# Three phases joined in one program, token mixing before the matmul, and slots laid out anew

## What was changed

The three phases become generators, one per engine, and one block runs them woven together: `JOIN_B` says after which steps c of phase a an engine takes how many steps of phase b, `JOIN_D` the same for phases b and d. Phase b's constants are loaded and folded during phase a, its first slots run in phase a's last steps, and phase d's constants are loaded during phase b. The buffers that phase b needs early have memory of their own; the other buffers and the PSUM banks share memory with phase a's, guarded by waits on phase a's semaphores. Phase d reads the updated weights from phase b's on-chip buffers. In phase a, token mixing moves ahead of the matmul: ScalarE makes four scaled copies of the transposed activations (mu and 1-mu, for k and for r, the latter shifted by one token), GpSimd adds them in pairs, and TensorE multiplies once by each weight. The order of the slots on all engines is new, and phase b's closing updates are reordered.

```diff
@@ phase_a, sync
         def load(b):
             wait(sp, "x1", b - UX)
+            wait(sp, "stats", b - 4, per=2 * NT)
...
             if on(c - 3):
                 max_rows_out(c - 3)
+            if on(c - 1):
+                gather(c - 1)
             if on(c + 2):
                 load_next(c + 2)
             if on(c - 3):
                 max_rows_in(c - 3)
-            if on(c - 1):
-                gather(c - 1)
@@ phase_a, tensor
         def ffn_kr(b):
-            wait(pe, "fzT", b)
+            wait(pe, "mixed", b, per=2)
...
-            for back in range(2):
-                nc.tensor.matmul(psA[:, 0:T], wk_t[:, back, :], FZT[:, b % 2, 1 - back:1 - back + T], start=(back == 0), stop=(back == 1))
-            for t in range(NT):
-                for back in range(2):
-                    at = t * P + 1 - back
-                    mm = nc.tensor.matmul(psA[:, T + t * P:T + (t + 1) * P], FZT[:, b % 2, at:at + P], wr_t[:, back, :], start=(back == 0), stop=(back == 1))
+            nc.tensor.matmul(psA[:, 0:T], wk_t[:], FX[:, 1, :], start=True, stop=True)
+            for t in range(NT):
+                mm = nc.tensor.matmul(psA[:, T + t * P:T + (t + 1) * P], FX[:, 0, t * P:(t + 1) * P], wr_t[:], start=True, stop=True)
             mm.then_inc(S["kr_ps"], 1)
...
-                if p == 1:
                     if on(c - 3):
                         max_t(c - 3)
+                if p == 1:
                     if on(c):
                         centre(c)
                 if p == 2:
+                    if on(c - 5):
+                        out_t(c - 5)
                     if on(c - 4):
                         pv(c - 4, 0)
                 if p == 3:
                     if on(c):
                         var(c)
-                    if on(c - 5):
-                        out_t(c - 5)
                     if on(c - 6):
                         fz_t(c - 6)
+                    if on(c - 5):
+                        on_t(c - 5)
                 if p == 4:
+                    if on(c - 4):
+                        pv(c - 4, 1)
+                    if on(c + 1):
+                        z_t(c + 1)
+                if p == 5:
                     if on(c - 6):
                         ffn_kr(c - 6)
-                if p == 5:
-                    if on(c - 4):
-                        pv(c - 4, 1)
-                    if on(c - 5):
-                        on_t(c - 5)
-                    if on(c + 1):
-                        z_t(c + 1)
@@ phase_a, scalar
         def fz_t(b):
...
             wait(act, "fzT_ps", b)
-            wait(act, "kr_ps", b - 2)
-            nc.scalar.activation(FZT[:, b % 2, 1:1 + T], psB[:, 0:T], ACT.Copy).then_inc(S["fzT"], 1)
+            wait(act, "mixed", b - 1, per=2)
+            for i in (1, 0):
+                nc.scalar.activation(FC[:, i, :], psB[:, 0:T], ACT.Copy, scale=vecs[:, 4 + i:5 + i]).then_inc(S["fzT"], 1)
+                nc.scalar.activation(FP[:, i, 1:T], psB[:, 0:T - 1], ACT.Copy, scale=past[:, i:i + 1]).then_inc(S["fzT"], 1)
...
                 if p == 0:
+                    if on(c - 3):
+                        max_parts(c - 3)
+                if p == 1:
                     if on(c - 5):
                         ot(c - 5, 1)
-                if p == 1:
-                    if on(c - 3):
-                        max_parts(c - 3)
...
-                if p == 4:
+                if p == 6:
                     if on(c - 6):
                         ffn_kr(c - 6)
@@ phase_a, gpsimd
+        def mix(b):
+            wait(pool, "fzT", b, per=4)
+            wait(pool, "kr_ps", b - 1)
+            for i in (1, 0):
+                nc.gpsimd.tensor_tensor(FX[:, i, :], FC[:, i, :], FP[:, i, :], ALU.add).then_inc(S["mixed"], 1)
@@ phase_b, vector: moved behind the last product of phase a
+        yield -6
+        dve.wait_ge(A["pv_ps"], NG * B)
+        nc.vector.memset(XT[:], 1.0).then_inc(S["zeros"], 1)
...
+        yield -5
@@ phase_b, sync
         def load(b):
             wait_s(sp, "z", b - 3)
+            sp.wait_ge(A["x2_out"][(b - 1) % 2], 16 * ((b - 1) // 2 + 1))
@@ phase_b, tensor, the end
+        pe.wait_ge(S["upd"], 1)
+        nc.tensor.matmul(psZ[:], fold[:], W1N[:], start=True, stop=True).then_inc(S["ends"], 1)
         wait_t(pe, "db1", TILES - 1)
...
@@ phase_d, tensor
-        pe.wait_ge(const_in, 16 * len(CONSTS))
+        yield -1
+        pe.wait_ge(const_in, B + 16 * len(CONSTS))
+        pe.wait_ge(M["upd"], 4)
@@ build
+JOIN_B = {12: 1, 13: 1, 14: 1, 15: 1, 16: 1, 17: 1, 18: 1, 19: 1, 34: 1, 36: 3, 37: 2}
+JOIN_D = {20: 1}
+
+
+def weave(a, b, d):
+
+    for c in a:
+        for _ in range(JOIN_B.get(c, 0)):
+            next(b)
+    for s in b:
+        for _ in range(JOIN_D.get(s, 0)):
+            next(d)
+    for _ in d:
+        pass
+
+
 def build(nc, dram, B):
-    for phase in (phase_a, phase_b, phase_d):
-        held = []
-        with phase(nc, dram, B, held):
-            pass
-
-        nc.clear_and_free_semaphores(held)
-        nc.all_engine_barrier()
+    held = []
+    fixed_ctx, fixed = fixed_b(nc)
+    a_sems, a = phase_a(nc, dram, B, held)
+    b_ctx, memory, b = phase_b(nc, dram, B, held, fixed, a_sems)
+    d_ctx, d = phase_d(nc, dram, B, a_sems, memory)
+    with nc.Block() as block:
+        @block.sync
+        def _(sp):
+            weave(a[0](sp), b[0](sp), d[0](sp))
...
```

More of the change, by code:

```diff
@@ L35, with fixed_b, sb @@
 KEYS = PM + P
+def fixed_b(nc):
+    ctx = ExitStack()
+    NB = 4
+    def sb(name, shape, dt=F32):
+        return ctx.enter_context(nc.sbuf_tensor("b_" + name, shape, dt))
+    ident, identb = sb("ident", [P, P]), sb("identb", [P, P], BF16)
+    wq_t, wk_t, wv_t, wo_t = (sb(n, [P, P]) for n in ("wq_t", "wk_t", "wv_t", "wo_t"))
+    w1_t, w2 = sb("w1_t", [P, HID]), sb("w2", [P, HID])
+    w2_t = sb("w2_t", [P, NC, P])
+    b1row, sel, fold, corner = sb("b1row", [P, HID]), sb("sel", [P, P]), sb("fold", [P, P]), sb("corner", [P, P])
+    w1f, wf = sb("w1f", [P, HID]), sb("wf", [P, 3, P])
+    maskb = sb("maskb", [P, 2, NB * P], BF16)
+    b1col, b2col = sb("b1col", [P, NC]), sb("b2col", [P, 1])
+    alpha, theta = sb("alpha", [P, 1]), sb("theta", [P, 1])
+    keep, step_w, step_b = sb("keep", [P, 1]), sb("step_w", [P, 1]), sb("step_b", [P, 1])
+    ones_c = sb("ones_c", [P, 1])
+    mhalf = sb("mhalf", [P, NT])
+    idle = sb("idle", [P, 1])
+    X = sb("X", [P, 3, NT, P])
+    st6, mv, rs = sb("st6", [P, NT, 6]), sb("mv", [P, NT, 2]), sb("rs", [P, NT])
+    Z = sb("Z", [P, UN, NT, P])
+    return ctx, (ident, identb, wq_t, wk_t, wv_t, wo_t, w1_t, w2, w2_t, b1row, sel, fold, corner, w1f, wf, maskb, b1col, b2col, alpha, theta, keep, step_w, step_b, ones_c, mhalf, idle, X, st6, mv, rs, Z)
 def phase_a(nc, dram, B, held):
@@ L115, in steps @@
             body(c)
+            yield c
     def on(b):
@@ L216, in body, with tensor @@
                 store(c - 6)
[L218 to L223, removed]
+        yield from steps(body)
+    def tensor(pe):
         def bias_columns():
@@ L283, in z_t @@
             wait(pe, "z", b)
-            wait(pe, "fzT", b - 7)
+            wait(pe, "fzT", b - 7, per=4)
             if 1 <= b < 7:
@@ L451, in _, with scalar @@
         bias_columns()
-        steps(body)
-    @block.scalar
-    def _(act):
+        yield from steps(body)
+    def scalar(act):
         for dst, src in ACT_CONSTS:
@@ L574, in body, with vector @@
                         proj_v(c + 1)
-        steps(body)
-    @block.vector
-    def _(dve):
+        yield from steps(body)
+    def vector(dve):
         def clear_values(u):
@@ L758, in body, with gpsimd @@
                     clear_values(p)
-        steps(body)
-    @block.gpsimd
-    def _(pool):
+        yield from steps(body)
+    def gpsimd(pool):
         nc.gpsimd.memset(expo[:, 0:4], -0.5).then_inc(S["prep"], 1)
@@ L866, in body, with phase_b @@
                 x_bias(c)
+            if on(c - 6):
+                kact(c - 6)
+                x2(c - 6)
+            if on(c):
                 qk_parts(c)
[L868 to L876, removed]
+        yield from steps(body)
+    S["x2_out"] = x2_out
+    return S, (sync, tensor, scalar, vector, gpsimd)
+def phase_b(nc, dram, B, held, fixed, A):
+    ctx, banks = ExitStack(), ExitStack()
     N = B + 1
@@ L884, in ps @@
     def ps(name, shape):
[L885 to L896, removed]
-    wpm = sb("wpm", [P, P])
[L898 to L904, removed]
+        return banks.enter_context(nc.psum_tensor("b_" + name, shape, F32))
+    (ident, identb, wq_t, wk_t, wv_t, wo_t, w1_t, w2, w2_t, b1row, sel, fold, corner, w1f, wf, maskb, b1col, b2col, alpha, theta, keep, step_w, step_b, ones_c, mhalf, idle, X, st6, mv, rs, Z) = fixed
+    wpm = sb("wpm", [P, P])
     XT, XT0 = sb("XT", [P, UN, T]), sb("XT0", [P, PM + T])
@@ L920, in phase_b @@
     B1N, B2N = sb("B1N", [P, NC]), sb("B2N", [P, 1])
```

(86 more changed lines are left out.)

233 lines of the change are left out of this document (129 added, 104 removed).

## What the kernel has to compute

```python
x = x + attn_a(_ln0(x))      # phase a
x = x + ffn(_ln0(x))         # phase a
x = x + attn_b(_ln0(x))      # phases b and d
x = x + ffn(_ln0(x))         # phase d

def attn_a(x):               # 16 heads of 8
    q, k, v = _ln(x) @ q_w + q_b, ...
    q, k = rotary(q, x), rotary(k, x)          # radius = clip((x @ rh_w + rh_b) / 100, 0.5, 2)
    scores = _ln(q) @ _ln(k).T / sqrt(8)
    return softmax(scores) @ v @ out_w + out_b

def attn_b(x):               # 4 heads, window 64, 64 memory tokens in front
    x_in = concatenate([mem, x], axis=1)
    out_swa = sliding_window_attention(x_in)
    # loss: 0.5 * sum((mlp(x_in) - out_swa) ** 2) over all 32 sequences
    grads = grad(loss)(w1, b1, w2, b2)
    upd = (1 - alpha) * p - theta * g           # each of w1, b1, w2, b2
    out_mem = mlp(upd, x_in)
    return sigmoid(out_swa @ lin1.T) * out_swa + sigmoid(out_mem @ lin2.T) * out_mem   # memory tokens dropped

def ffn(x):
    x_prev = shift x by one token (0 for the first)
    xr = mu_r * x + (1 - mu_r) * x_prev
    xk = mu_k * x + (1 - mu_k) * x_prev
    return sigmoid(xr @ W_r.T) * (relu(xk @ W_k.T) ** 2 @ W_v.T)
```

## Where the time went without the edit

| what | us |
| --- | --- |
| median of 3 runs | 1560.99 |
| lowest, highest | 1552.26, 1565.27 |
| profiled execution | 1551.38 |
| its span | 1549.6 |

### Profiler output for the unedited kernel

How to read it: one execution, slowest core, us unless ns; L and a number is a source line. 1 busy time by engine, 2 the same in 40 slices (tenths; PEclk the granted TensorE clock), 3 DMA queues, 4 the chain that set the end, 5 groups by cost and what they waited for, 6 DMA issues and landing times. The chain is left out here.

```text
span 1549.6 us, 32924 instructions
## 1 busy us (share of the span) xinstructions
PE 1370.4 (88%) x10627; PEld 913.1 (59%) x10690; DVE 1140.3 (74%) x2898; ACT 915.5 (59%) x2490; POOL 452.7 (29%) x753
## 2 busy tenths in 40 slices
PE   4689999999999999883799999999999997699997
PEld 3345555555555555442566666666666664588886
DVE  5778888888888888732577777777777775378886
ACT  2267777777777777670456555555655552355553
POOL 4335545555555555321001000000100000133222
PEclk8689999999999999996899999999999999799998
DMA  2221222222222222202001000100100000332321
GB/s 70 67 68 53 72 70 75 74 74 74 75 67 75 75 75 71 66 10 62 17 22 32 22 22 22 32 22 22 32 21 22 22 21 21 87 87 84 86 83 39
DMA packets 103261, 80.89 MB, mean 52 GB/s; under 512 B 14436, under 2 KB 95780, under 8 KB 103092
## 3 DMA queue, kind: packets, MB, share of 16 engines
q1 hardware_dynamic: 102244, 78.63, 17.8%
q10 hardware_dynamic: 848, 0.15, 0.1%
HBM read 50.42 MB, written 28.31 MB: 51 GB/s over the span
## 5 line engine op out<-in xcount | busy, mean ns | idle before, releaser
L610 DVE TENSOR_REDUCE a_MX<-a_psS 128x4 f32<-128x1024 f32 x256 | 312.5, 1221 | 71.2 <-PE a_psS L244 71.2
L470 ACT ACTIVATE a_PT<-a_psE 128x512 f32<-128x512 f32 x512 | 278.2, 598 | 74.4 <-PE a_psE L257 71.0
L244 PE MATMUL a_psS<-a_KS,a_QS 48*128 48x256 f16 x1024 | 104.2, 283 | 52.9 <-DVE a_MX L610 37.0
L271 PE MATMUL a_psV<-a_PT,a_VX 128*32 128x256 f32 x2048 | 139.8, 391 | 0.5 <-ACT a_PT L470 0.5
L1437 POOL TENSOR_TENSOR b_SWB<-b_b2col,b_SW 128x128 f32<-128x128 f32 x65 | 26.3, 404 | 316.8 <-ACT b_SW L1188 316.8
L1216 ACT ACTIVATE b_HT<-b_psR 128x512 f32<-128x512 f32 x65 | 38.8, 597 | 121.0 <-PE b_psR L1070 121.0
L244 PEld LDWEIGHTS a_psS<-a_KS,a_QS 48*128 48x128 bf16 x1024 | 30.0, 95 | 135.8 <-DVE a_MX L610 62.5
L257 PE MATMUL a_psE<-a_QS,a_KS 50*128 50x256 bf16 x1024 | 100.0, 273 | 5.1 <-ACT a_PT L470 5.0
L1311 DVE SCALAR_TENSOR_TENSOR b_DZ<-b_U,b_psD 128x512 f32<-128x512 f32 x65 | 44.7, 688 | 80.7 <-PE b_psD L1032 79.1
L1222 ACT ACTIVATE b_PR<-b_psL,b_mx 128x128 f32<-128x128 f32 x260 | 92.4, 365 | 5.9 <-DVE b_mx L1335 5.9
L1057 PE MATMUL b_psL<-b_KT,b_QT 128*128 128x128 f32 x520 | 69.3, 277 | 23.4 <-issue 18.7
(11 more groups left out here) (275 smaller groups left out, 3461.6 us busy)
## 6 DMA issues: line engine op xcount, KB each, us to landing
a_KS<-kparts SPq DMA_DIRECT2D x64, 192.0 KB
a_QS<-qparts SPq DMA_DIRECT2D x128, 96.0 KB
qparts<-a_QP SPq DMA_DIRECT2D x64, 96.0 KB, 2.2
a_X<-x_in SPq DMA_DIRECT2D x32, 128.0 KB, 2.7
kparts<-a_KP SPq DMA_DIRECT2D x64, 64.0 KB, 2.1
x<-a_X SPq DMA_DIRECT2D x32, 128.0 KB, 2.1
b_X<-x SPq DMA_DIRECT2D x32, 128.0 KB, 2.3
zT<-b_XT SPq DMA_DIRECT2D x32, 128.0 KB, 1.7
```

The lines of the kernel that those rows point to most:

```text
L244: mm = nc.tensor.matmul(psS[:, s, t, :], QS[rows, b % UK, p, t * P:(t + 1) * P], KS[rows, b % UK, p, :], start=True, stop=True)
L271: mm = nc.tensor.matmul(psV[32 * h:32 * h + 32, 0:T], VX[:, b % UV, kt, at:at + 32], PT[:, gg, kt, h, :], start=(gg == 0 and kt == 0), sto ...
L470: nc.scalar.activation(PT[:, g % 2, :, h + s, :], psE[s][:], ACT.Exp).then_inc(S["exp"], 1)
L610: nc.vector.reduce_max(MX[:, b % 2, :].rearrange("q (s n) -> q s n", s=2)[:, :, 2 * p:2 * p + 2], psS[:], AX.X).then_inc(S["max"], 1)
```

## A guess before measuring

TensorE was taken to bound the steady first phase, busy 371.45 of 400 us. Savings of 35 us (steps), 30 us (first joint) and 21 us (second joint), 86 us off 1552 to 1565 us, gave 1470 us, range 1443 to 1500 us.

## Timing with the edit

New time over old: 0.9634, so faster.

| | us |
| --- | --- |
| before, median of 4 runs | 1557.87 (1552.26 to 1565.27) |
| after, median of 4 runs | 1500.88 (1500.11 to 1503.43) |
| ratio | 0.9634, 95% interval 0.9588 to 0.9681 |
| span of the profiled execution | 1501.7, was 1549.6 |

The kernel is faster by 3.7%. The forecast was 1470 us with a range of 1443 to 1500 us; the measured 1500.88 us lies 0.9 us above it. Of the 86 us that were forecast to go, 57 went by the medians and 48 by the two profiled executions: the one before (1551.38 us) was faster than all four runs of its kernel, the one after (1503.43 us) the slowest of its four.

A forecast was written before the change was run, and what follows sets the result against it.

The forecast's parts named there:

- the joint between the second and third phase: From last weight gradient to third phase's first matmul, 25.5 us: only update, fold and copy stay, about 4 us; 21 us go.
- the joint between the first and second phase: From the last product with the values to the second phase's first transpose, 41 us apart: 30 us go.
- 35 us from a shorter step: First phase: a step falls from 20.0 to about 18.9 us, 1.1 us less, over 32 steps.
- TensorE losing 1.1 us of matmuls: First phase: half the mixing matmuls for k and r go, taking TensorE from 18.6 to 17.5 us a step.
- some idle time would stay: First phase: TensorE and VectorE, at 17.5 and 17.3 us, wait for each other through the score banks; step about 18.9 us.
- The forecast's way to the other side: First phase: ScalarE's four passes delay exponentials, a step grows 2.6 us, kernel 1590 us; chance of slower 0.03.
- The restart at the full clock: Third phase's start: the clock, at half speed in the gap before it, should cost the restart less; no size given.
- The order of the first phase's engines: Steady step: TensorE 17.5 us level with VectorE 17.3 us, ScalarE third at 15.0 plus 1.2 us, GpSimd off the path.

## Review

### Why the prediction was right in direction and too large

The kernel went from 1557.87 to 1500.88 us, ratio 0.9634 (0.9588 to 0.9681). In the two profiled executions, 48 us apart, it got faster at three places. About 20 us came from the first phase's steady steps, chiefly because TensorE no longer waits there for a transfer, the gather of the next keys and queries. Another 20 us came from the joint between the second and third phase, where the barrier and the trip of the weights through DRAM are gone. About 7.5 us net came from the joint between the first and second phase. The forecast said 35, 21 and 30.

**The step that failed first: the joint between first and second phase, 30 us forecast, 7.5 us measured.** The gap from the last product with the values to the second phase's first transpose did close, from 41.0 to 16.5 us; the forecast had left 11 us of it. But the forecast priced only the gap and put its surroundings at nothing. The first phase's tail in front of it (from the last sequence's ZT copy, ScalarE's copy of its transposed activations, to the last product with the values) grew by 7.8 us, and the second phase's first slot behind it by 9.3 us: 17.0 of the 24.5 us were given back, and from that ZT copy to the second phase's first logits the time went from 132.4 to 124.9 us.

The tail grew because the fold of the second phase's weights (matmuls that work a mean and a bias into them once) was put between two tail steps, where ScalarE's exponentials set the pace and had to wait 8.07 us; without the fold's matmuls the tail was 5.4 us shorter. The new mixing's longer chain has its part too: with the old mixing put back the tail was 3.3 us shorter. The first slot grew because VectorE's memsets stand in front of the first phase's last sequence, and that sequence's work, at a granted clock of 0.50, stands in front of the second phase's query copy on ScalarE. This second part is read from the order in the trace and was not tried by itself. Weaving as a whole still pays: with every phase's program run to its end first, the kernel took 1518.78 us, and the same stretch 137.4 us.

**The second: 35 us from a shorter step, taken over 32 steps; 19.8 us measured.** The steady step came out at 18.99 us, against 18.9 us forecast. The start was misread: 20 copies in 400 us were taken as a step of 20.0 us, but the mean over 24 steps was 19.86 us. And the gain was applied to all 32 sequences, while only some 24 steps are steady. 24 x 0.87 = 21 us is what was there to gain; the filling of the pipeline took 1.1 us longer, which leaves the 19.8 us up to the last ZT copy.

**The reason given for the shorter step was wrong, so that its length was met is luck.** The forecast credited it to TensorE losing 1.1 us of matmuls. With the old mixing put back into the new kernel the step was 19.18 us (19.25 us in the mean) and the kernel took 1502.26 us, ratio 0.9615, the same as with the new mixing within the intervals. So the new mixing gives 0.2 to 0.3 us a step and nothing to the kernel that can be told from zero. Most of the gain was a wait that the forecast never named: SyncE had to wait for the row maxima, 5 us a step, before it could issue the gather, and TensorE waited for that gather in 400 us for 16.8 us ahead of weight loads and 11.0 us ahead of matmuls (the two overlap in part), which made steps of 19.6 to 22.1 us among those of 19.3 us. The kernel before with only this gather issued first had a mean step of 19.33 us and was 16.7 us faster, ratio 0.9894.

The 0.87 us can be followed through the runs: 19.86 us before, 19.33 us with the gather issued first, 19.25 us with the new slots and the old mixing, 18.99 us with everything. That is 0.53 us for the gather, 0.08 us for the rest of the slots and 0.26 us for the mixing, in this order; in the old slots the same mixing cost 4 us. In the kernel after, SyncE's wait for the row maxima is 35.0 us in 400 us, not 101.6 us, and the gather's place in SyncE's program no longer matters: issued late again there, it left the step at 18.98 us.

**Why fewer matmuls were worth so little.** The mixing matmuls took 0.9 us a step less (2.0 and 1.1 us), TensorE was busy 0.6 us less, and the step was 0.26 us shorter than with the old mixing in the same slots. TensorE's idle time grew by about 0.4 us a step, and one wait that is not there with the old mixing is as long: once a step its matmuls wait 0.42 us for exponentials that ScalarE starts only behind its four mixing passes. This is read from the traces; no run takes the passes out. The other candidate, that GpSimd's additions slow VectorE, was tried: with the additions cut down, VectorE had 0.7 us a step less to do, and the step shrank by 0.06 us while VectorE's waits for scores rose from 6.8 to 21.1 us in 400 us. The forecast said that some idle time would stay, and let the whole 1.1 us through all the same.

**The forecast's way to the other side was nearly right about the mixing.** It had ScalarE's four passes in one slot delay the exponentials and lengthen the step by 2.6 us. With the new mixing alone in the old slots the step was 23.9 us, 4 us longer, and the kernel took 1673.13 us, ratio 1.0781. The wait was TensorE's, 3.4 us a step for passes and additions together ahead of the mixing matmuls, and the clock fell behind it. In the changed kernel the new order puts 3.6 us between the transpose and those matmuls (414.78 and 418.42 us in one step), and of the forecast's delay of the exponentials the 0.42 us stay. So the new slots were needed for the new mixing, and the pair together is worth 0.34 us a step more than the gather's release.

**What held.** The joint between second and third phase: 25.5 to 5.5 us, 20 us against the 21 us forecast. It is as short without weaving, so weaving is not the cause. In the kernel before, SyncE issued the last store of weights at 1313.85 us, the third phase's first load, behind the barrier, at 1323.01 us, and the load of its activations at 1328.63 us; all of this is gone from the path. How much of it is the barrier, the trip of the weights and the new order of the closing updates was not taken apart. The restart at the full clock, which the forecast mentioned without a price, was worth little: from the third phase's first matmul to the end it took 218.1 us, was 218.6 us. The order of the first phase's engines held too: TensorE and VectorE ended level, at 17.8 us a step each (17.5 and 17.3 us were forecast; on VectorE the difference is its slowing under GpSimd's additions).

On that slowing, the Trainium skill, SBUF — State Buffer, section "SBUF: two separate sides", says that VectorE and GpSimd share a pair of ports, and that a VectorE operation with two SBUF inputs and a GpSimd operation that reads SBUF shut each other out for a whole instruction. The trace agrees: the two-input Newton steps took 0.67 and 0.65 us under the additions and 0.22 us without them, while the row maxima, read from PSUM, took 1.22 us in either case.

### What to carry to other kernels

Before a saved instruction is priced, look whether the steady steps are equally long; if they are not, the longest ones can name a wait. Here it was a DMA queue held up by an unrelated wait in front of the transfer, and to move two lines of SyncE's program was worth 16.7 us, where the removed matmuls were worth nothing measurable. When two programs are woven, price the whole stretch from the last steady step of the one to the first of the other, not the gap, and keep one-time work of the second off the engines that pace the first one's drain. Work taken from one of several engines that hand buffers to and fro may only become a wait: here 0.7 us a step less work for VectorE shortened the step by 0.06 us. A run with that work cut shows this, busy times don't.

### What the runs showed of the hardware

- 128x64 VectorE operations with two SBUF inputs took 0.65 to 0.67 us instead of 0.22 us while GpSimd's 128x256 additions ran; a reduction from PSUM took 1.21 us beside a GpSimd operation of that size, and 1.22 us in the mean.
- ScalarE's 128x256 copy out of PSUM with a per-partition scale took 474 ns, the same copy with no scale 386 ns.
- After TensorE had waited 3.4 us, a 128x256 fp32 matmul (two in the trace) took 1.22 us at a granted clock of 0.50 instead of 0.70 us at 1.00, the two levels of 1.2 and 2.4 GHz, and steps with one such wait ran at a granted clock of 0.86 in the mean. The Trainium skill, TensorE: Matmul & The Clock Gate, section "What's actually happening", says that the gate follows how busy the engine has been recently; the 0.86 against 1.00 of the kernel whose steps have no long wait agrees.
